# New orders in the first stages of a state-space, feed-forward and attention kernel, and one batch's decays spread by DMA instead of by TensorE

## The edit

1. In the state-space part of batch 0, VectorE's `dt_sum(1)` and `dt_max(1)` (second half of the tokens) stand earlier in its list; ScalarE's copies of batch 1's transposes stand ahead of the `gain_half` they stood behind; TensorE's decay and row-sum orders are exchanged in places.
2. In the weave of steps 0 to 4, two of the four late second-norm tiles are made by GpSimd instead of VectorE, VectorE takes one of the PSUM copies and one affine half from ScalarE, makes the evictions of steps 2 and 3 inside its `second_half`, ahead of the sums it made them behind, and `sums(1)` is moved behind the B sum of step 2. At the start `a_low(1)` stands behind the two first `b_low`.
3. Batch 1's decays (float32) are stored to DRAM, 64 KB per half, and come back by four DMAs a tile, each of which reads one row for 32 partitions. The selection on VectorE, the two matmuls a tile and the low part of those decays are gone.
4. Some hooks of later units (`add_bb`, the group sums) move by a step.

```diff
+    dec1_d = nc.dram_tensor("dec1_scratch", [R, S], F32).ap()
...
+            def load_decay(t):
+
+                for j in range(P // C):
+                    sp.dma_start(bb[C * j:C * (j + 1), :],
+                                 dec1_d[P // C * t + j].partition_broadcast(C)).then_inc(dec1_in, 16)
...
+                    if t == 0 and gs == at - 3:
+                        sp.wait_ge(dec_f, 3)
+                        for h in range(2):
+                            sp.dma_start(dec1_d[:, h * HALF:(h + 1) * HALF],
+                                         sp_f[64 * h:64 * h + R]).then_inc(dec1_st, 16)
                     if t == 0 and gs == at - 2:
                         for h in range(2):
                             sp.wait_ge(xn1_st[h], 16 * 4)
-                        sp.wait_ge(dec_rdy, 4)
+                        sp.wait_ge(dec1_st, 16 * 2)
                         sp.wait_ge(dt_mm, 4)
+                        sp.wait_ge(scan_done, 2 * T)
+                        load_decay(0)
                         sp.dma_start(x_slot, xn1_d[0]).then_inc(xn1_in, 16)
...
                     if gs == at + 1 and t + 1 < T:
+                        sp.wait_ge(scan1, t + 1)
+                        load_decay(t + 1)
                         sp.wait_ge(s1_tp, t + 1)
                         sp.dma_start(x_slot, xn1_d[t + 1]).then_inc(xn1_in, 16)
...
                 if n == 0:
-                    pool.wait_ge(z_rdy[2], T)
+                    pool.wait_ge(rs_rdy, 5)
+                    pool.wait_ge(xn1_st[1], 16 * 4)
+                    for i in (5, 7):
+                        if i == 7:
+                            pool.wait_ge(z_tp[2], 6)
+                        nc.gpsimd.tensor_scalar(late_zt(i), xs[0][:, i, :].rearrange("p (e c) -> p e c", e=2),
+                                                st[:, NORM2, RS, i:i + 1], st[:, NORM2, NB, i:i + 1], ALU.mult,
+                                                ALU.add).then_inc(z_odd, 1)
+                    pool.wait_ge(z_rdy[2], 6)
+                    pool.wait_ge(z_odd, 2)
...
-            token_tile(0, 7)
             decay_tile(0, 0)
             decay_tile(0, 1)
+            token_tile(0, 7)
...
+            token_tile(1, 6)
             row_sums(1, 0)
-            token_tile(1, 6)
-            row_sums(1, 1)
             token_tile(1, 7)
-            row_sums(1, 2)
-            row_sums(1, 3)
+            for i in range(1, 4):
+                row_sums(1, i)
...
                 if (gs, k) == (1, 3):
                     states(1, 6)
-                if (gs, k) == (2, 1):
                     states(1, 7)
...
-                    if gs == at - 1:
-                        pe.wait_ge(sel_rdy, t + 1)
-                        pe.wait_ge(dec_rdy, 4)
-                        pe.wait_ge(z_ev[2], T)
-                        for h in range(2):
-                            rows = slice(2 * h * R, 2 * (h + 1) * R)
-                            last = nc.tensor.matmul(tp[0][:, h * HALF:(h + 1) * HALF], bcur[rows], dec_q[rows],
-                                                    start=True, stop=True)
-                        last.then_inc(dec1_bc, 1)
...
             softplus_l(0)
+            decay(0)
             z_copy(0, 6)
-            decay(0)
...
-            for t in range(5):
+            for t in range(4):
+                z_copy(1, t + 3)
                 gain_half(t)
-                z_copy(1, t + 3)
+            z_copy(1, 7)
+            gain_half(4)
+            gain_half(5)
             root(NORM2, 3, lo)
-            for t in range(5, T):
-                gain_half(t)
+            gain_half(6)
+            gain_half(7)
...
-                for i in range(4, T):
+                for i in range(4, 7):
                     z_copy(2, i)
                 act.wait_ge(z_ev[2], T)
-                for t in (6, 7, 2, 3):
+                for t in (7, 2, 3):
...
             def scan_tile(t):
 
                 x = xnat[:, 0, :]
                 dve.wait_ge(gain_rdy, t + 1)
-                dve.wait_ge(dec1_bc, t + 1)
-                nc.vector.tensor_tensor_scan(x, tp[0][:], x, 0.0, ALU.mult, ALU.add).then_inc(scan1, 1)
-                if t + 1 < T:
-                    select(t + 1)
+                dve.wait_ge(dec1_in, 16 * P // C * (t + 1))
+                nc.vector.tensor_tensor_scan(x, bb[:], x, 0.0, ALU.mult, ALU.add).then_inc(scan1, 1)
...
             scan(0, 3)
+            dt_sum(1)
             output(0, 1)
             gain(5)
             scan(0, 4)
             output(0, 2)
-            dt_sum(1)
+            dt_max(1)
             gain(6)
             scan(0, 5)
             output(0, 3)
             gain(7)
             scan(0, 6)
             output(0, 4)
-            dt_max(1)
             scan(0, 7)
...
-                if gs == 2:
                     dve.wait_ge(rs_rdy, 5)
                     dve.wait_ge(xn1_st[1], 16 * 4)
-                    for i in range(4, T):
-                        z_tile(i)
+                    z_tile(4)
+                    evict(2)
+                    z_tile(6)
+                    evict(3)
+                    dve.wait_ge(z_tp[2], T)
+                    nc.vector.tensor_copy(xn[0][:, :, 7 * P:T * P],
+                                          tp[1][:].rearrange("p (t s) -> p t s", t=T)).then_inc(z_ev[2], 1)
                     dve.wait_ge(z_ev[2], T)
-                    for t in (4, 5, 0, 1):
+                    for t in (4, 5, 0, 1, 6):
                         fn_half(t, 1)
...
-                if gs == 7:
-                    dec_low(2)
-                if gs == 8:
-                    select(0)
...
             a_low(0)
-            a_low(1)
             dve.wait_ge(z_ev[2], 4)
             for t in range(2):
                 fn_half(t, 0)
             b_low(0, P2, 0)
             b_low(0, P2, 1)
+            a_low(1)
             for gs in range(STEPS * NU):
...
-                if gs:
+                if gs and gs not in (3, 4):
                     evict(gs - 1)
                 made = more and p in differences(n) and not loads_t(n)
-                if gs == 2:
-                    second_half(gs)
                 if made:
                     b_add(n, p, h)
+                if gs == 2:
+                    sums(1)
                 if gs + 2 < STEPS * NU:
                     a_low(gs + 2)
...
-                sums(gs)
+                if gs != 1:
+                    sums(gs)
```

More of the change, by code:

```diff
@@ L231, in build @@
         cols = sb("cols", [P, NCOL])
-        bcur = sb("bcur", [P, P], F32R)
         sel = sb("sel", [P, R])
@@ L282, in build @@
         rs_rdy = sem("rs_rdy")
+        z_odd = sem("z_odd")
         z_rdy = [sem(f"z_rdy{n}") for n in range(4)]
@@ L300, in build @@
         xn1_st = [sem(f"xn1_st{i}") for i in range(2)]
-        sel_rdy = sem("sel_rdy")
         xn1_in, x1b_in = sem("xn1_in"), sem("x1b_in")
-        dec1_bc, scan1, s1_tp = sem("dec1_bc"), sem("scan1"), sem("s1_tp")
+        scan1, s1_tp = sem("scan1"), sem("s1_tp")
         u1_add, u1_done = sem("u1_add"), sem("u1_done")
         b1_st = sem("b1_st")
+        dec1_st, dec1_in = sem("dec1_st"), sem("dec1_in")
         v_seq = sem("v_seq")
@@ L743, in token_tile @@
                     pe.wait_ge(z0_rdy, i - 3)
+                elif n == 2 and i > 4:
+                    pe.wait_ge(z_odd, 1 if i == 5 else 2) if i % 2 else pe.wait_ge(z_rdy[2], 6)
                 else:
@@ L779, in row_sums @@
                 if b and i == 4:
-                    pe.wait_ge(z_ev[2], 7)
+                    pe.wait_ge(z_ev[2], T)
                 dst = tp[0] if b and h else ps[1]
@@ L912, in group_hooks @@
                 for b in range(B):
-                    if gs == step(UNITS_F * (b + 1), 10):
+                    if gs == step(UNITS_F * (b + 1), 11):
                         pe.wait_ge(g_mean, b + 1)
@@ L918, in group_hooks @@
                                          start=True, stop=True).then_inc(g_mm, 1)
-                    if gs == step(UNITS_F * (b + 1), 12):
+                    if gs == step(UNITS_F * (b + 1), 13):
                         pe.wait_ge(g_dev, b + 1)
@@ L1022, in decay @@
                 functions(SET_EXP)
-                if g == 2:
-                    act.wait_ge(dec_bc, 2 * T)
                 act.wait_ge(dt_rdy, g + 1)
@@ L1027, in decay @@
                 nc.scalar.activation(sp_f[rows], sp_v[rows], ACT.Exp, scale=acol[rows, 1:2]).then_inc(dec_f, 1)
-                nc.scalar.activation(dst[rows], sp_v[rows], ACT.Exp, scale=acol[rows, 1:2]).then_inc(dec_h, 1)
+                if g < 2:
+                    nc.scalar.activation(dst[rows], sp_v[rows], ACT.Exp, scale=acol[rows, 1:2]).then_inc(dec_h, 1)
             def gain_half(t):
@@ L1381, in dec_low @@
                 dve.wait_ge(dec_h, g + 1)
-                for h in ((0,), (1,), (0, 1))[g]:
-                    rows, dst = slice(64 * h + R, 64 * h + 2 * R), dec_q
```

(7 more changed lines are left out.)

## The computation

```python
def _L0_conv_ref(x, log_A, w_dt, b_dt, g_ssm, b_ssm, g_ffn, b_ffn, W1, bb1, W2, bb2):
    xn = _ln(x, g_ssm, b_ssm)
    A_cont = -jnp.exp(log_A)
    dt = jax.nn.softplus(jnp.einsum('bsrc,c->bsr', xn, w_dt) + b_dt)
    log_a = dt * A_cont                       # the decay of a row r at token s is exp(log_a)
    cs = jnp.cumsum(log_a, axis=1)
    log_M = cs[:, :, None, :] - cs[:, None, :, :]
    M = jnp.where(tmask[None, :, :, None], jnp.exp(log_M), 0.0)
    ssm_out = jnp.einsum('btjr,bjrc->btrc', M, xn) + x
    fn = _ln(ssm_out, g_ffn, b_ffn).reshape(b, s, d * d)
    h = jax.nn.gelu(fn @ W1 + bb1, approximate=False)
    y = (h @ W2 + bb2).reshape(b, s, d, d)
    return ssm_out + y
# layer 1: group norm, q/k/v, a softmax over 1024x1024, the product with the values, a last product
```

## Baseline

| | before |
|---|---|
| median of 3 runs (range) | 2286.95 us (2286.05 to 2287.05) |
| profiled execution, its own time | 2286.48 us |
| its span in the trace | 2284.7 us |
| TensorE matmul busy | 2238.1 us, 98% |
| VectorE busy | 1821.4 us, 80% |
| ScalarE busy | 1164.7 us, 51% |
| GpSimd busy | 160.0 us, 7% |
| TensorE busy in the stretch 0 to 50 us / 50 to 160 us | 36.5 / 87.0 us |
| TensorE busy in 160 to 200 us / 200 to 500 us | 39.1 / 300.0 us |

### Profiler output for the unedited kernel

How to read it: one execution, slowest core, us unless ns; L and a number is a source line. 1 busy time by engine, 2 the same in 40 slices (tenths; PEclk the granted TensorE clock), 3 DMA queues, 4 the chain that set the end, 5 groups by cost and what they waited for, 6 DMA issues and landing times.

```text
span 2284.7 us, 25816 instructions
## 1 busy us (share of the span) xinstructions
PE 2238.1 (98%) x10104; PEld 1846.1 (81%) x10104; DVE 1821.4 (80%) x1825; ACT 1164.7 (51%) x1266; POOL 160.0 (7%) x136
## 2 busy tenths in 40 slices
PE   6789999999999999999999999999999999999999
PEld 5678888888888788888888887888888888888887
DVE  8788799898778996887788779876776788767766
ACT  4565454464555454544535555347744553477442
POOL 3200000000000000000000000000010000000100
PEclk9899999999999999999999999999999999999999
DMA  4465636446475754352542664446277644462752
GB/s 168 146 138 129 166 90 142 138 123 148 122 225 129 217 133 111 91 100 68 129 112 58 182 184 111 74 111 146 40 164 202 187 111 72 113 142 43 163 142 83
DMA packets 149207, 294.29 MB, mean 129 GB/s; under 512 B 5984, under 2 KB 30560, under 8 KB 149088
## 3 DMA queue, kind: packets, MB, share of 16 engines
q0 software_dynamic: 52272, 106.96, 27.0%
q1 hardware_dynamic: 96672, 185.61, 23.1%
q10 hardware_dynamic: 144, 0.06, 0.0%
HBM read 212.92 MB, written 29.36 MB: 106 GB/s over the span
## 4 chain that ended last, share of the span: by engine, by line
PE 91%; DVE 6%; issue 2%; ACT 1%; POOL 0%; DVEq 0%; POOLq 0%; ACTq 0%
PE ps L941 88%; PE tp L735 1%; DVE ring_lo L1552 1%; PE ps L783 1%; DVE pb_lo L1552 1%; DVE pb_raw L1641 0%; DVE pb_raw L1642 0%; DVE pb_raw L1636 0%; DVE pb_raw L1635 0%; DVE pb_raw L1640 0%; DVE reg_h L1698 0%; DVE reg_f L1392 0%; DVE vs L1593 0%; DVE reg_w L1580 0%; ACT pb_hi L1150 0%
## 5 line engine op out<-in xcount | busy, mean ns | idle before, releaser
L941 PE MATMUL ps<-pb_hi,ring_hi 128*128 128x512 f32 x3136 | 972.0, 391 | 18.1 <-DVE pb_lo L1552 9.8
L941 PE MATMUL ps<-pb_lo,ring_hi 128*128 128x512 f32 x3136 | 967.0, 390 | 0.0
L941 PE MATMUL ps<-pb_hi,ring_lo 128*128 128x512 f32 x3136 | 966.8, 390 | 0.0
L941 PEld LDWEIGHTS ps<-pb_hi,ring_hi 128*128 128x128 f32 x3136 | 585.4, 188 | 145.6 <-issue 22.5
L941 PEld LDWEIGHTS ps<-pb_lo,ring_hi 128*128 128x128 f32 x3136 | 589.4, 188 | 123.4
L941 PEld LDWEIGHTS ps<-pb_hi,ring_lo 128*128 128x128 f32 x3136 | 589.2, 188 | 123.0
L1128 ACT ACTIVATE ring_hi<-reg_w 128x1024 fp32r<-128x1024 f32 x190 | 201.4, 1060 | 373.4 <-PE ps L941 316.9
L1552 DVE TENSOR_TENSOR ring_lo<-reg_w,ring_hi 128x1024 fp32r<-128x1024 f32 x192 | 234.1, 1220 | 78.4 <-ACT ring_hi L1128 78.3
L1128 ACT ACTIVATE ring_hi<-reg_h 128x1024 fp32r<-128x1024 f32 x108 | 114.7, 1062 | 285.3 <-PE ps L941 219.0
L1698 DVE TENSOR_TENSOR reg_c<-reg_c,ps 128x1024 f32<-128x1024 f32 x124 | 151.0, 1218 | 113.7 <-PE ps L941 113.6
L1150 ACT ACTIVATE pb_hi<-pb_raw 128x1024 fp32r<-128x1024 f32 x116 | 123.0, 1061 | 143.7 <-DVE pb_raw L1642 55.7
(11 more groups left out here) (198 smaller groups left out, 1619.3 us busy)
## 6 DMA issues: line engine op xcount, KB each, us to landing
reg_w<-in_L_conv_W SPq DMA_DIRECT2D x64, 1024.0 KB, 5.2
reg_w<-in_L_conv_W POOLq DMA_DIRECT2D x32, 1024.0 KB, 8.6
reg_h<-reg_h POOLq DMA_DIRECT2D x16, 1024.0 KB, 8.0
reg_f<-reg_f POOLq DMA_DIRECT2D x13, 1024.0 KB, 9.3
reg_f<-x_scratch SPq DMA_DIRECT2D x24, 512.0 KB, 6.9
reg_w<-reg_w POOLq DMA_DIRECT2D x10, 1024.0 KB, 8.4
reg_c<-reg_c POOLq DMA_DIRECT2D x9, 1024.0 KB, 8.6
x_scratch<-reg_c SPq DMA_DIRECT2D x16, 512.0 KB, 7.6
```

What stands on the lines that cost most here:

```text
L941: last = nc.tensor.matmul(ps[h][:, e * HALF:(e + 1) * HALF], w[:, e * P:(e + 1) * P], m, start=p in (P1, P5, P2) and k == 0 and i == 0, st ...
```

## Timing with the edit

New time over old: 0.9953, so close to no change.

The changed kernel takes 2274.93 us (median of five runs, 2274.37 to 2276.87). The kernel before, run beside it, takes 2286.05 us (2285.29 to 2287.05). The ratio is 0.9953 with a 95% interval of 0.9942 to 0.9964: faster by 11 us, or 0.5%. The profiled execution took 2275.68 us, and its span in the trace is 2273.9 us, 10.8 us under the span before. Between 50 and 160 us TensorE was busy for 85.9 us in the kernel before, not for the 87.0 us of the table ahead.

What follows compares the result with a forecast made beforehand. TensorE was taken as nearly gapless from about 166 us, so gains come from the chain ahead or TensorE's own work: 4.5 + 1.1 + 1.5 + 3.4 = 10.5 us, giving 2276.5 us, between 2270 and 2284.

Steps and rivals of the forecast that it cites:

- the weave of steps 0 to 4: Steps 0 to 4: evictions move into VectorE's idle time, a sum comes in; about one of two times 1.2 us: 1.5 us.
- the new place of `dt_max(1)`: Chain before step 0: `dt_max(1)` ahead of two gains, scans and outputs, 5.2 us; transposes partly wait anyway, so 4.5 us.
- The low part taken off the path ahead of step 0: Start of step 0: one of two low parts, 2.27 us together, leaves the path; 1.1 us gained.
- The eight pairs of matmuls for batch 1's decays: Batch 1, where TensorE is full: eight pairs of 0.43 us leave the chain; 3.4 us gained.
- strongest way to the other side: Batch 1's scans: decays return late behind weights, 2 us or more a tile; about 2292 us; chance of slower 0.05.
- TensorE is busy nearly without a gap: From about 166 us on: time counts only if taken from the chain ahead or from TensorE's own work.

## Review

### Why the prediction held in sum, and where a step of it missed

The prediction was 2276.5 us in a range of 2270 to 2284; 2274.93 us was measured. That the sum is this near is in part luck: one of its four terms, 1.5 us, was not there, and 2.4 us that it did not have made up for it.

**The main cause is the new place of `dt_max(1)`.** `dt_max(1)` is the operation of VectorE from which ScalarE makes the decays of the second half of batch 0's tokens. The prediction said that these decays, ScalarE's copies, the row sums and the scans all follow it, and that moving it ahead of 5.2 us of other work is worth 4.5 us. The mechanism is shown from both sides. That order alone in the kernel before starts step 0 at 84.75 us instead of 91.75 us and takes 0.9982 (0.9973 to 0.9991) of its time; taking it out of the changed kernel starts step 0 at 92.42 us instead of 85.70 us and gives back 6 of the 11 us (ratio 0.9979, 0.9969 to 0.9988). The term was too small: by itself the order is worth 7.0 us at step 0, of which 4.4 us are left in the medians. TensorE had stood idle for 6.1 us for the copy behind that operation and came back at the lower clock (granted clock 0.50), with three tiles of transposes ahead of the row sums, two of which took 1.95 and 1.84 us; without that wait two tiles are left there, of 0.94 and 1.06 us.

**The low part taken off the path ahead of step 0** was put at 1.1 us. TensorE's wait ahead of step 0 fell from 6.51 to 5.37 us, which is that. Together with the term above 5.6 us were forecast at step 0, and 6.05 us came. They are less than 7.0 + 1.1 us for two reasons. The other orders of this stage gave nothing and cost some 0.8 us: the last row sums end at 69.75 us with the VectorE order alone, and at 70.50 to 70.52 us in three kernels that have the changed kernel's whole first stage. Which of those orders costs it was not tested. In the profiled execution of the changed kernel itself they end at 71.84 us, 1.3 us later again; there the granted clock was 0.50 from 54 to 57 us, where it stayed at 1.00 in the three.

**The step that missed is the weave of steps 0 to 4**, the order in which the rest of batch 0's second half is worked in between the first products. The prediction gave it 1.5 us: two evictions leave VectorE's list, one sum (`sums(1)`) comes in, so about one of two times 1.2 us is gained. Next to nothing was gained: the second half of step 8 starts 74.77 us after step 0 where it was 74.11 us before, and 74.01 us with the old weave put back into the changed kernel. The balance of VectorE's work was counted right; what was not looked at is who reads the sum. ScalarE copies it and VectorE needs that copy next, so VectorE stands still for 1.18 us, just the 1.2 us that it was to gain. With the sum moved into VectorE's idle time behind the eviction of step 2, the wait is gone, and the way from step 0 to the first scan tile's transposes falls from 96.80 to 94.56 us. The 0.7 us between 74.77 and 74.11 us is TensorE's clock in step 0: its first twelve matmuls took 5.46 us instead of 4.72 us. Without them the way is 69.31 us, and 69.39 us before.

**The eight pairs of matmuls for batch 1's decays** were put at 3.4 us, 0.43 us each, and 2.98 us came between the second half of step 8 and the last token transposes. With the pairs put back, that end is 3.07 us later after the start of step 0. The size is near because two things that the prediction did not have nearly cancel. A pair cost more than its own 0.43 us: up to the first tile's transposes, where nothing waits, the way fell from 22.69 to 22.03 us (188.55 - 165.86, 182.50 - 160.47), by 0.66 us. Against that, the transposes of four of the eight tiles now wait for the scan, 1.2 us in all.

The prediction's strongest way to the other side, decays that come back late behind the weights in the queue, did not come about. In the changed kernel a quarter tile landed 3.2 us after its issue in the median and 7.5 us at most; the first four were issued from 165.0 us on and used at 177.8 us. The Trainium skill, "DMA: Bandwidth & Descriptors", Rules for kernel authors, advises to issue a DMA early and to wait on its semaphore late, so that its fixed cost overlaps; the trace agrees, with 12.8 us between the two here.

**What the prediction did not have** is 2.4 us at the two ends of the feed-forward parts (1.14 and 1.29 us). The change also takes one x1 tile's statistics a step earlier. It was read as one of several hooks that move by a step, and no row was looked up for it. The prediction held that from about 166 us on TensorE is busy nearly without a gap. But in the kernel before its work from 758 to 797 us hangs on VectorE's list, with waits of 0.59, 0.58 and 0.27 us, and so it does at the end of batch 1's part (0.84, 0.84 and 0.28 us up to 1411 us). Four statistics of 0.6 us stood in each of these lists, and the change takes two of them out. With that one line put back the first of these stretches is 1.21 us longer and the second 1.30 us. So 10.5 us were forecast and 10.8 us came off the span: 6.05 - 0.66 + 2.98 + 1.14 + 1.29.

### What to carry to other kernels

Before an operation is moved in one engine's list, look up who reads it: `dt_max(1)` paid more than the way it was moved because three engines stood behind it, and `sums(1)` cost what two removed evictions gave because its reader's reader came next. A shift "by a step" was worth its whole duration here (1.21 us of two times 0.6) where a chain of another engine ends last, so each such line of a diff needs a look at the waits around its step. Taking small matmuls off a full TensorE paid close to their time in the chain (2.98 of 3.4 us), with what replaces them issued 12.8 us ahead of its first use; the waits that came with it took back a part.

### What was not expected of the hardware

TensorE waits 5.4 us ahead of step 0 in the changed kernel and with the old weave put back, and the two kernels are alike up to there, but the granted clock fell and rose at different places. In the changed kernel it fell to 0.50 (1.2 of 2.4 GHz) within the microsecond from 84 us, more than half way through the wait, and rose within the microsecond from 91 us, about 6 us after the start at 85.70 us. With the old weave it was at 0.50 from 83 us on and rose within the microsecond from 89 us, less than 4 us after the start at 86.31 us. So with the old weave the clock fell earlier in the wait, and less of the slow stretch was left for the matmuls behind it. The busy time by stretches shows it (from:to us, length, busy us and instructions of TensorE's matmuls, its weight loads, VectorE, ScalarE and GpSimd, then the granted clock, DMA share and GB/s); first the changed kernel, then the one with the old weave:

```profile
84.00:85.00 1.00, 0.00 (x0) 0.00 (x0) 0.79 (x1) 1.00 (x2) 1.00 (x2) 0.86 0.00 0
...
90.00:91.00 1.00, 1.00 (x3) 0.34 (x2) 0.00 (x0) 0.89 (x1) 1.00 (x2) 0.50 0.00 0
91.00:92.00 1.00, 1.00 (x5) 0.57 (x5) 0.80 (x1) 0.17 (x1) 0.41 (x1) 0.73 0.00 0
92.00:93.00 1.00, 1.00 (x8) 0.87 (x7) 1.00 (x2) 0.00 (x0) 0.00 (x0) 1.00 1.06 92
```

```profile
82.00:83.00 1.00, 0.00 (x0) 0.00 (x0) 1.00 (x2) 0.97 (x3) 0.90 (x1) 0.98 0.00 0
83.00:84.00 1.00, 0.00 (x0) 0.00 (x0) 0.70 (x2) 0.82 (x2) 1.00 (x1) 0.50 0.00 0
...
88.00:89.00 1.00, 1.00 (x3) 0.72 (x3) 1.00 (x2) 0.00 (x0) 1.00 (x2) 0.50 0.00 0
89.00:90.00 1.00, 1.00 (x4) 0.82 (x3) 0.98 (x1) 0.00 (x0) 1.00 (x1) 0.60 0.00 0
90.00:91.00 1.00, 1.00 (x5) 0.56 (x4) 0.00 (x0) 0.28 (x1) 1.00 (x2) 1.00 0.00 0
```

That is 0.86 us over the first twelve matmuls (5.46 against 4.60 us), as much as the differences that the smaller experiments look for. The start of step 0 itself lay between 84.37 and 86.31 us in five kernels with the same work up to there, and the clock differs there too. In the two late ones (85.70 and 86.31 us) it was at 0.50 from 54 to 57 and from 56 to 59 us; in the other three (84.37 to 84.39 us) it stayed at 1.00. The same microsecond of the changed kernel and of the one with `sums(1)` moved into VectorE's idle time:

```profile
54.00:55.00 1.00, 1.00 (x5) 1.00 (x6) 0.96 (x2) 0.31 (x1) 0.00 (x0) 0.50 1.00 371
```

```profile
54.00:55.00 1.00, 1.00 (x10) 0.91 (x9) 0.97 (x2) 0.18 (x1) 0.00 (x0) 1.00 1.04 406
```

The Trainium skill, "TensorE: Matmul & The Clock Gate", Part 1: The HAM clock gate, calls the number of slow matmuls after a cold start run-variable; the traces agree, with 4.60 and 5.46 us for the same twelve. So small differences were read from marks at both ends of a stretch, not from the end time.
